# Position table of odd attention units laid by ScalarE, and units weighed in pairs

## What was changed

For every odd unit but the first one of the first image, ScalarE copies the position table, repeated four times, into the score bank (`lay_pos`), and TensorE adds the products onto it; the table is held in a second, transposed form for that (`pos_rows`, 64 KB more in the pack `middle`). Even units keep the four matmuls. `weigh` is called for two units in every second slot, and the turned probabilities have four buffers in place of two. The output projection of slots 6 to 8 is split: its part without attention stands ahead of `weigh`, the part with attention behind it. A smaller DMA scratch area makes room.

```diff
@@ -33,6 +33,7 @@
 
 RING = 4
 TURN_LAG = 2
+TURNED = 4
 TOK = WIN * WIN
 HEADS = 4
 HC = HALF // HEADS
@@ -196,6 +197,7 @@
     order = np.array([wy * WIN + s * G + g for g in range(G) for s in range(S) for wy in range(WIN)])
     pos = a["pos_emb"][0][:, order][:, :, order].reshape(2, 2, TOK, TOK)
     out["pos"] = pos.transpose(0, 3, 1, 2).reshape(P, P)
+    out["pos_rows"] = out["pos"].T
     for name in ("amp_w", "amp_b", "pha_w", "pha_b"):
         main = np.repeat(np.repeat(a[name].reshape(4, 4).T[:, None], KX, 1).reshape(P, 4), H, 1)
         out[name] = np.concatenate([main, np.tile(a[name], (P, 1))], 1)
@@ -205,7 +207,7 @@
 PACKS = {
     "first": ("ident", "neg_mean_of", "avg_of", "qk_scale", "b_qk", "blocks", "wqk"),
     "weights": ("conv",),
-    "middle": ("pick", "sel", "fh", "wv", "b_v", "v_ones", "pos", "fh32", "fw", "even_head", "odd_head", "low_rows", "high_rows"),
+    "middle": ("pick", "sel", "fh", "wv", "b_v", "v_ones", "pos", "pos_rows", "fh32", "fw", "even_head", "odd_head", "low_rows", "high_rows"),
     "last": ("wa", "b_out", "re_rows", "im_rows", "amp_w", "amp_b", "pha_w", "pha_b", "inv_w", "inv_h", "wx"),
 }
 
@@ -307,7 +309,7 @@
 
         smax = sb("smax", [P, 2, 2 * R])
         prob = sb("prob", [P, RING, BANK])
-        probT = sb("probT", [P, 2, BANK])
+        probT = sb("probT", [P, TURNED, BANK])
         att_even = sb("att_even", [P, GRP * TOK])
         att_u = sb("att_u", [P, CH * TOK])
         sums_of = sb("sums_of", [P, GRP * TOK])
@@ -331,7 +333,7 @@
             qk_done qkf_ready part1_ready rest_ready part2_ready part3_ready blocks_ready blocks0_out blocks1_out blocks2_out even_rows_in odd_rows_in sel_done xw_ready v_done v_ready
             z_done zs_ready z32_ready u_done us_ready f_done cos_ready ri_ready turns_ready ss_ready amp_ready den_ready
             rec_ready quo_ready atan_ready arg_ready trig_ready g_ready p_done p_ready y_done x2_ready
-            s_done diff_ready prob_ready tr_done probT_ready pv_done even_ready au_ready att_ready att_done
+            pos_ready s_done diff_ready prob_ready tr_done probT_ready pv_done even_ready au_ready att_ready att_done
             out_ready out_stored mid_in conv_in""".split()
         sm = {n: sem(n) for n in names}
         xin_in = [sm["even_xin_in"], sm["odd_xin_in"]]
@@ -342,6 +344,14 @@
 
             if not isinstance(count, int) or count > 0:
                 eng.wait_ge(sm[name], count)
+
+        def laid(i, u):
+
+            return u % 2 == 1 and (i, u) != (0, 1)
+
+        def times_laid(i, u):
+
+            return (CH * i + u - 1) // 2
 
         def landing(i):
 
@@ -614,8 +624,11 @@
                         pe.wait_ge(rows_in[n % 2], READ * (n // 2 + 1))
                 free(pe, "diff_ready", CH * i + u - 1)
                 o = s_ps[u % 2]
-                for r in range(R):
-                    mm(o[:, r * P:(r + 1) * P], pos_turned, cs["ident"][:, :], is_transpose=True, start=r == 0, stop=False, skip_group_check=True)
+                if laid(i, u):
+                    pe.wait_ge(sm["pos_ready"], times_laid(i, u))
+                else:
+                    for r in range(R):
+                        mm(o[:, r * P:(r + 1) * P], pos_turned, cs["ident"][:, :], is_transpose=True, start=r == 0, stop=False, skip_group_check=True)
                 for r in range(R):
                     qs, ks = (qk_op[i % 2][:, r, o_, u].rearrange("p h i -> p (h i)") for o_ in range(2))
                     last = mm(o[:, r * P:(r + 1) * P], qs, ks, start=False, stop=r == R - 1, skip_group_check=True)
@@ -638,7 +651,7 @@
                     free(pe, "au_ready", NGRP * i + u // GRP - 1)
                 for r in range(R):
                     last = mm(o_ps[u // GRP % 2][32 * r:32 * r + 32, (u % GRP) * P:(u % GRP + 1) * P], v_op[:, r, u, :],
-                              probT[:, u % 2, r * P:(r + 1) * P], start=True, stop=True, skip_group_check=True)
+                              probT[:, u % TURNED, r * P:(r + 1) * P], start=True, stop=True, skip_group_check=True)
                 last.then_inc(sm["pv_done"], 1)
 
             def output_rest(i, s):
@@ -662,11 +675,6 @@
                         last = mm(A[s][rows, g * P:(g + 1) * P], att[:, g * S + s, rows], cs["wa"][:, t2 * P:(t2 + 1) * P],
                                   start=False, stop=g == G - 1, skip_group_check=True)
                 last.then_inc(sm["att_done"], 1)
-
-            def output(i, s):
-
-                output_rest(i, s)
-                output_att(i, s)
 
             def warm(count, bank=0):
 
@@ -723,8 +731,10 @@
                     run(side, 6, prev, lambda: output_att(prev, 0))
                     run(side, 7, prev, lambda: output_att(prev, 1))
                 else:
-                    run(last, at(6, 6, 8), prev, lambda: output(prev, 0))
-                    run(last, at(7, 7, 8), prev, lambda: output(prev, 1))
+                    run(side, at(6, 6, 8), prev, lambda: output_rest(prev, 0))
+                    run(last, at(6, 6, 8), prev, lambda: output_att(prev, 0))
+                    run(at(last, last, side), at(7, 7, 8), prev, lambda: output_rest(prev, 1))
+                    run(last, at(7, 7, 8), prev, lambda: output_att(prev, 1))
                 run(last, at(6, 7, 7), nx2, lambda: conv(nx2, 0))
                 run(last, at(6, 9, 9), nx2, lambda: conv(nx2, 1))
                 run(side, 8, nxt, lambda: dft_cols(nxt, 0))
@@ -746,7 +756,9 @@
                     for step in side.get(u, []):
                         step()
                     for i, v in behind(u - TURN_LAG - 1, prev, cur):
-                        weigh(i, v)
+                        if v % 2 == 1:
+                            weigh(i, v - 1)
+                            weigh(i, v)
                     for step in last.get(u, []):
                         step()
 
@@ -855,6 +867,12 @@
                     act.wait_ge(sm["y_done"], 2 * i + n + 1)
                     a(x2[:, n * 4 * H:(n + 1) * 4 * H], A[n][:, 0:4 * H], ACT.Abs).then_inc(sm["x2_ready"], 1)
 
+            def lay_pos(i, u):
+
+                act.wait_ge(sm["diff_ready"], CH * i + u - 1)
+                a(s_ps[u % 2][:, :].rearrange("p (r x) -> p r x", r=R), cs["pos_rows"][:, :].unsqueeze(1).to_broadcast([P, R, P]),
+                  ACT.Copy).then_inc(sm["pos_ready"], 1)
+
             def exps(i, u):
 
                 act.wait_ge(sm["diff_ready"], CH * i + u + 1)
@@ -863,8 +881,8 @@
             def take_turned(i, u):
 
                 act.wait_ge(sm["tr_done"], CH * i + u + 1)
-                free(act, "pv_done", CH * i + u - 1)
-                a(probT[:, u % 2, :], t_ps[:, :], ACT.Copy).then_inc(sm["probT_ready"], 1)
+                free(act, "pv_done", CH * i + u - TURNED + 1)
+                a(probT[:, u % TURNED, :], t_ps[:, :], ACT.Copy).then_inc(sm["probT_ready"], 1)
 
             def take_values(i, half):
 
@@ -926,6 +944,9 @@
                 run(side, at(11, 14, 14), nxt, lambda: amplitude(nxt))
                 run(side, 15, nxt, lambda: take_values(nxt, 0))
                 for u in range(CH):
+                    for i, v in ahead(u + 1, cur, nxt):
+                        if laid(i, v):
+                            lay_pos(i, v)
                     for step in first.get(u, []):
                         step()
                     if u % GRP == GRP - 1:
@@ -1387,7 +1408,7 @@
         "pha_w": np.asarray(L1_conv_pha_w), "pha_b": np.asarray(L1_conv_pha_b),
         "proj_w": np.asarray(L1_conv_proj_w), "proj_b": np.asarray(L1_conv_proj_b)})
     data.update(shape_constants())
-    nc = bacc.Bacc("TRN2", target_bir_lowering=False, num_devices=1)
+    nc = bacc.Bacc("TRN2", target_bir_lowering=False, num_devices=1, dynamic_dma_scratch_size=4096)
     own = [np.ascontiguousarray(x[c * IMAGES:(c + 1) * IMAGES]) for c in range(NCORES)]
     x_ap = nc.dram_tensor("x", own[0].shape, F32, kind="ExternalInput").ap()
     out_ap = nc.dram_tensor("out", own[0].shape, F32, kind="ExternalOutput").ap()
```

## What the kernel has to compute

```python
sim = jnp.einsum('bhic,bhjc->bhij', q, k) + pos_emb      # 8x8 windows, 4 heads
attn = jax.nn.softmax(sim, axis=-1)
out = jnp.einsum('bhij,bhjc->bhic', attn, v)
```

## The kernel as it stood

| | before |
|---|---|
| time, median of 3 runs (lowest to highest) | 256.6 us (255.03 to 256.67) |
| time of the profiled execution | 256.07 us |
| its span, slowest core (all cores) | 254.3 us (248.5 to 254.3) |
| TensorE matmul busy | 221.4 us, 87% |
| VectorE busy | 195.0 us, 77% |
| ScalarE busy | 160.6 us, 63% |
| GpSimd busy | 104.6 us, 41% |
| chain that ended last, by engine | TensorE 50%, VectorE 12%, ScalarE 11%, issue 6%, DMA 6% |

### Profiler output for the unedited kernel

The page is one execution under the profiler, slowest core; times in us unless marked ns, Lnnn a source line. Parts: engine busy times, 40 slices in busy tenths (PEclk is TensorE's granted clock), DMA queues, the critical chain, the costliest instruction groups (busy, mean ns, idle before and its releaser), DMA issues.

```text
span 254.3 us, 5765 instructions; the slowest of 8 cores (248.5 to 254.3 us)
## 1 busy us (share of the span) xinstructions
PE 221.4 (87%) x2219; PEld 165.7 (65%) x2219; DVE 195.0 (77%) x367; ACT 160.6 (63%) x290; POOL 104.6 (41%) x167
## 2 busy tenths in 40 slices
PE   5785796828999999999999998899999878999891
PEld 1432473617857778778767787677778756877671
DVE  1055597794478989999958999999568989877862
ACT  2242742865768778985745899737759895856400
POOL 0005054878408362596280445971933180420000
PEclk9999999975999999999999999999999999999998
DMA  6990147899994000010799100209990000003003
GB/s 152 222 263 5 43 107 223 155 242 306 218 214 74 0 3 3 21 66 30 224 218 221 56 3 0 84 3 276 220 240 17 0 0 4 3 0 86 0 0 85
DMA packets 11756, 25.97 MB, mean 102 GB/s; under 512 B 1360, under 2 KB 6608, under 8 KB 11600
## 3 DMA queue, kind: packets, MB, share of 16 engines
q1 hardware_dynamic: 11584, 25.32, 40.3%
q10 hardware_dynamic: 144, 0.26, 0.4%
HBM read 17.19 MB, written 8.39 MB: 101 GB/s over the span
## 4 chain that ended last, share of the span: by engine, by line
PE 50%; DVE 12%; ACT 11%; issue 6%; DMA 6%; SPq 5%; POOL 0%; ACTq 0%; DVEq 0%; POOLq 0%
PE t_ps L629 9%; PE s_ps L618 8%; PE o_ps L640 6%; PE a_ps L524 4%; DMA qk_rows<-qk_blocks 4%; PE s_ps L621 3%; PE a_ps L596 3%; ACT probT L867 3%; PE a_ps L597 3%; DMA qk_op<-qk_rows 3%; PE a_ps L563 2%; DVE smax L1250 2%; PE a_ps L662 2%; DVE prob L1259 2%; SPq L427 2%
## 5 line engine op out<-in xcount | busy, mean ns | idle before, releaser
L861 ACT ACTIVATE prob<-prob 128x512 f32<-128x512 f32 x64 | 40.3, 630 | 22.7 <-DVE prob L1259 22.3
L1250 DVE TENSOR_REDUCE smax<-s_ps 128x8 f32<-128x512 f32 x64 | 43.4, 678 | 14.2 <-PE s_ps L621 14.2
L867 ACT ACTIVATE probT<-t_ps 128x512 f32<-128x512 f32 x64 | 37.8, 591 | 18.4 <-PE t_ps L629 18.1
L618 PE MATMUL s_ps<-c_first,c_middle 128*128 128x128 f32 x256 | 42.0, 288 | 8.2 <-DMA qk_op<-qk_rows 7.0
L1259 DVE TENSOR_TENSOR prob<-s_ps,smax 128x512 f32<-128x512 f32 x64 | 44.3, 692 | 2.2
L629 PE MATMUL t_ps<-c_first,prob 128*128 128x128 f32 x256 | 39.9, 279 | 6.3 <-ACT probT L867 6.3
L618 PEld LDWEIGHTS s_ps<-c_first,c_middle 128*128 128x128 f32 x256 | 29.0, 146 | 18.1 <-issue 8.1
L629 PEld LDWEIGHTS t_ps<-c_first,prob 128*128 128x128 f32 x256 | 27.7, 144 | 8.4 <-issue 5.4
L640 PE MATMUL o_ps<-probT,v_op 128*32 128x128 f32 x512 | 27.4, 287 | 0.3 <-ACT probT L867 0.3
L621 PE MATMUL s_ps<-qk_op 96*128 96x128 bf16 x256 | 25.3, 221 | 0.0
L621 PEld LDWEIGHTS s_ps<-qk_op 96*128 96x128 bf16 x256 | 20.2, 99 | 0.8
(11 more groups left out here) (154 smaller groups left out, 448.3 us busy)
## 6 DMA issues: line engine op xcount, KB each, us to landing
qk_op<-qk_rows SPq DMA_DIRECT2D x24, 256.0 KB, 8.9
qk_rows<-qk_blocks SPq DMA_DIRECT2D x9, 512.0 KB, 3.7
qk_op<-qk_rows SPq DMA_DIRECT2D x6, 512.0 KB, 7.9
out<-out_sb SPq DMA_DIRECT2D x8, 256.0 KB, 6.4
xin<-x SPq DMA_DIRECT2D x6, 256.0 KB, 9.3
qk_op<-qk_rows SPq DMA_DIRECT2D x8, 192.0 KB, 6.3
qk_rows<-qk_blocks SPq DMA_DIRECT2D x3, 384.0 KB, 5.7
c_last<-in_last SPq DMA_DIRECT2D x1, 1105.0 KB, 15.1
```

What stands on the lines that cost most here:

```text
L618: mm(o[:, r * P:(r + 1) * P], pos_turned, cs["ident"][:, :], is_transpose=True, start=r == 0, stop=False, skip_group_check=True)
L861: a(prob[:, u % RING, :], prob[:, u % RING, :], ACT.Exp).then_inc(sm["prob_ready"], 1)
L867: a(probT[:, u % 2, :], t_ps[:, :], ACT.Copy).then_inc(sm["probT_ready"], 1)
L1250: st.did(v_.tensor_reduce(smax[:, u % 2, :], seg, AX.X, ALU.max))
```

## Measured

Slower: a run takes 5.4% more time than it did.

| | before | after |
|---|---|---|
| time, median of 4 runs (lowest to highest) | 256.55 us (255.03 to 256.67) | 269.73 us (268.59 to 272.2) |
| after against before, 95% interval | | 1.0541 (1.045 to 1.0632) |
| span of the profiled execution, slowest core | 254.3 us | 266.8 us |
| mean granted TensorE clock, by core | 0.961 to 0.981 | 0.920 to 0.952 |
| TensorE matmul busy | 221.4 us | 211.4 us |

The kernel is 5.4% slower, 13.2 us by the medians. The page of the kernel before has the granted clock in 40 slices, in tenths of full speed, as

The account below looks back on a forecast made before the run. The prediction took the attention turns to be bound in alternation by TensorE and by ScalarE with VectorE. It summed 10 - 4 - 2 - 2 = 2 us less, from 256.6 to 254.5 us, range 248.5 to 261.0 us.

Parts of the forecast that it names:

- Ten microseconds saved on TensorE's part of the path: Attention turns: the table's matmuls, about 20 us of the chain for 64 units, go for 31 units, so 10 us leaves.
- A new wait, 0.4 us at two or three places per image, 2 us: Where TensorE has no other work, odd units' scores start some 0.4 us later; with the lost gain there, 2 us more.
- Four microseconds back for ScalarE's added work: Where the chain runs over ScalarE, as in most of 154 to 170 us, 7 copies of 591 ns give back 4 us.
- nearly none: ScalarE from 138 to 154 us: busy 14.05 of 16 us, so four more copies leave it almost no room.
- Two microseconds for VectorE's pace: VectorE, busy 15.34 of 16 us from 138 to 154, allows at most 0.66 of about 2 us there; 2 us off overall.
- The way to the slower side: Strongest opposing case, TensorE and ScalarE waiting in turn: 264 us at worst, about 261 us likeliest; slower by over 1%: 0.27.
- the ring between TensorE and ScalarE: Every eviction, copy and score alternates between both engines: 0.4 us in half of 31 places, ScalarE's stretches grow 6 us.

## Afterwards

### Why the forecast of a small gain was wrong

The main cause: ScalarE's copy of the table stands in its order behind the eviction of turned probabilities and whatever else is queued there, and TensorE's next step needs it. TensorE idled 31.3 us in 21 gaps that did not exist before, and the longer gaps brought its clock down to 1.2 GHz for up to 10 us each. The kernel went from 256.55 to 269.73 us, +5.4%. Idle work placed inside six of the gaps held the clock at 2.4 GHz and gave 8 us back (261.86 us, ratio 1.020); with the copy placed one slot earlier in ScalarE's order and nothing else altered the kernel took 260.42 us (ratio 1.016), 9.3 us less, by shorter waits and hardly by the clock (mean granted clock 0.926 to 0.950 by core, against 0.920 to 0.952). Together that is more than the 13 us lost, so the two may not be added up: once TensorE waits less, the half clock that is left costs less. No run had both remedies.

The forecast of 254.5 us was a sum of one saving and three losses.

- **Ten microseconds saved on TensorE's part of the path.** This failed. The matmuls of the table went from 42.0 to 23.8 us, but the time on the path became a wait. Even with the copy moved earlier and cut to one column, so that it hardly cost ScalarE anything, the kernel took 255.89 against 255.77 us. There TensorE waited 10.9 us for the eviction of turned probabilities in place of 6.3 us before, and 6.6 us for the copy, and one stretch ran at half clock. How the missing gain is split between these was not measured.
- **A new wait, 0.4 us at two or three places per image, 2 us.** That TensorE would wait was right; the size was not. The term does not even come out of its own numbers: two or three places in each of four images are 8 to 12 places, or 3.2 to 4.8 us, before any lost gain. And the 0.4 us was read from the old timeline, where the weighing of a unit stood between the turning and the next scores. The change moves that work to the other side of the wait. So TensorE idled 1.27 us at ten places and two units took 3.93 us in place of 3.22, a loss of 0.7 us a pair; and where ScalarE had table loads, values or exponents ahead of the copy the wait was 2 to 3 us, six times. With the laying alone, units weighed singly, the gap was 0.92 us and the ratio 1.041 (interval 1.0349 to 1.0477, which touches that of the whole change, 1.045 to 1.0632).
- **The clock.** It was in no term of the sum, and with the copy where the change puts it, it was the largest: 7 to 8 us of 13. The trace before had an example to learn from: TensorE was busy for 0.17 of the 4 us from 52 to 56 us, and from 56 to 64 us the granted clock was 0.50, though TensorE was busy for all of the last 4 us. The Trainium skill, TensorE: Matmul & The Clock Gate, section "Why this matters for your kernels", says that a stretch of idling between bursts of matmuls puts TensorE back at half rate; this trace agrees, with a granted clock of 0.50 behind gaps of 2.41 and 2.97 us, which are shorter than the gaps that the page warns of.
- **Four microseconds back for ScalarE's added work.** The 18 us of copying were right (18.5 us measured). With the copies early, making them one column wide gave 4.5 us, which agrees with the 4 us, but in part by luck: the 4 us were meant for seven copies in stretches where the path runs over ScalarE, and no run looked at those alone. The remark that four more copies would leave ScalarE "nearly none" of its room from 138 to 154 us was too mild: 14.05 us and four copies of 0.59 us are 16.4 us, more than the 16 us of the stretch.
- **Two microseconds for VectorE's pace.** No run tested it. After the change VectorE waited 21.2 us for scores, against 14.2 us before, so it was not the limit there; but with the copy one slot earlier it had 21% of the chain, against 12% before, so it may hold back part of the gain once the waits are short.
- **The way to the slower side.** It named the ring between TensorE and ScalarE and put it at about 261 us, at worst 264 us. The mechanism was the right one. The figures were not: 0.4 us at half of the 31 places, 6 us on ScalarE and 4 us gained make 264.8 us, and nothing leads to the 261 us. That the kernel takes 261.86 us with the clock held up is therefore luck; it came from waits three times as long. The half clock was no part of it.

Bunching the weighing and splitting the output played no part by themselves (256.89 against 256.15 us without the laying). Beside the laying, weighing in pairs took work out of the gap that could have filled it.

The loss was also uneven. From the first to the last scores of the last image the kernel before took 38.7 us (194.61 to 233.34) and the kernel after 48.4 us (197.02 to 245.41), nearly 10 of the 12.5 us by which the spans differ. The last image has no later image's convolution or spectrum to fill the gaps. With idle work in six gaps, four of them in the last image, it was 43.3 us.

### What to carry to other kernels

Before work is moved from the engine that sets the pace to one with room, draw both engines' orders and ask what stands right ahead of the moved piece and who waits behind it: 0.6 us of copying cost a gap of 1.27 us because its engine first had to do something that itself waited. Place such a piece as early as its own inputs allow, here one slot, and keep independent work, such as the weighing, between the handing over and the waiting. Price every new gap of TensorE twice, once as idle time and once as the stretch at half clock behind it; small blocks of idle matmuls inside the gaps tell the two apart, if they are sized to fit. Six that fitted gave 261.86 us; twelve turnings ahead of nearly every wait held the clock as well, but stood on the path themselves, and the kernel took 269.42 us.

### What the runs showed of the hardware

The full clock did not survive gaps that were short beside the work around them. TensorE had been busy without a break from 99.1 to 105.4 us, then idled 2.41 us until 107.80 us, and the granted clock fell to 0.50 for about 7 us. After 2.97 us of idling until 202.10 us it was 0.50 for about 10 us, although TensorE was busy throughout most of that time.

Twenty idle turnings of 128x128, 2.35 us of matmul time in place of most of that wait of 2.97 us, were enough to leave the clock at 1.00; gaps of 1.27 us at regular places elsewhere left it at 1.00 too, with two units taking 3.93 us.

The length of the last gap alone did not decide. With the copy one slot earlier TensorE did the same work right ahead of two gaps, idled 1.92 us in the one and 1.93 us in the other, and the clock fell behind the first and stayed behind the second (timeline, then stretches of 4 us):

```profile
106.11 0.38 PE L634 MATMUL s_ps<-qk_op 96*128 96x128 bf16 x4 [1.92 <-ACT s_ps L873]
...
158.87 0.38 PE L634 MATMUL s_ps<-qk_op 96*128 96x128 bf16 x4 [1.93 <-ACT s_ps L873]
```

```profile
108.00:112.00 4.00, 3.65 (x34) 3.11 (x34) 2.82 (x5) 3.06 (x8) 3.68 (x6) 0.65 0.12 44
...
160.00:164.00 4.00, 3.40 (x54) 2.47 (x53) 3.44 (x7) 3.64 (x9) 3.76 (x5) 1.00 0.31 124
```

Why they differ stays open.

An activation of ScalarE that copies a 128x128 table four times over, from SBUF into a PSUM bank of 128x512, took 597 ns, as long as an eviction of that size from PSUM to SBUF (593 ns).
